# Norm-tile double buffering, DMA turning of four local tiles, output weights signalled in pairs, and a pipelined second norm in an eight-core transformer layer

**Profile.** One profiled execution on the slowest core, in us unless ns is written; L12 is line 12 of the kernel. 1 busy time (PEld: TensorE's weight loads), 2 busy tenths in 40 slices (PEclk: granted clock), 3 DMA queues, 4 the chain that ended last, 5 costly groups with the idle time before them and its releaser, 6 DMA issues.

```text
span 2186.7 us, 29052 instructions; the slowest of 8 cores (2117.8 to 2186.7 us)
## 1 busy us (share of the span) xinstructions
PE 1942.4 (89%) x9880; PEld 827.7 (38%) x10070; DVE 1314.2 (60%) x1816; ACT 638.9 (29%) x888; POOL 56.6 (3%) x96
## 2 busy tenths in 40 slices
PE   2758798978978798889959899999999999999998
PEld 2323233323323233333324444444444444444443
DVE  5736566756656566666315656666588886344646
ACT  2424454545434444445633321111100000000000
POOL 0000000000000000000100000000000000000000
PEclk9879899999989899999979999999999999999999
DMA  9586678787678878785464489999799994547725
GB/s 233 135 138 131 182 175 198 200 196 174 182 178 204 139 190 200 188 214 129 75 166 154 154 296 334 331 338 332 263 315 322 324 341 170 192 136 249 259 69 212
DMA packets 234142, 460.19 MB, mean 210 GB/s; under 512 B 157712, under 2 KB 157968, under 8 KB 193936
## 3 DMA queue, kind: packets, MB, share of 16 engines
q1 hardware_dynamic: 223440, 421.09, 62.4%
q0 software_dynamic: 10560, 37.23, 10.7%
HBM read 437.69 MB, written 16.78 MB: 208 GB/s over the span
## 4 chain that ended last, share of the span: by engine, by line
PE 68%; DMA 16%; DVE 7%; SPq 3%; issue 3%; ACT 2%; another core or an unknown queue 1%; DVEq 0%; POOL 0%; ACTq 0%; POOLq 0%
PE pT L454 8%; PE pSA L586 7%; PE pG L454 7%; DMA XS<-w_t 7%; PE pSB L586 7%; DMA AB<-MID 4%; PE pDN L586 3%; PE pAV L586 3%; PE pT L586 3%; PE pG L586 3%; SPq L1138 3%; PE pAV L492 3%; PE pSA L606 2%; PE pSB L606 2%; PE pDN L496 2%
## 5 line engine op out<-in xcount | busy, mean ns | idle before, releaser
L964 ACT ACTIVATE MID<-pSA,BIA 128x1024 bf16<-128x1024 f32 x212 | 222.1, 1047 | 435.9 <-PE pSA L474 303.6
L454 PE MATMUL pG<-XA,WQS 128*128 128x512 bf16 x967 | 236.9, 382 | 3.6 <-issue 2.3
L454 PE MATMUL pT<-XA,WQS 128*128 128x512 bf16 x909 | 220.1, 380 | 5.8 <-DVE MID L660 2.7
L964 ACT ACTIVATE MID<-pSB,BIA 128x1024 bf16<-128x1024 f32 (+1 forms) x212 | 207.4, 978 | 0.0
L669 DVE TENSOR_REDUCE AS<-XA 128x1 f32<-128x2048 f32 x88 | 199.3, 2278 | 0.0
L586 PE MATMUL pSA<-MID,WQS 128*128 128x512 bf16 x721 | 164.1, 383 | 7.3 <-DVE XA L764 6.5
L496 PE MATMUL pDN<-MID,ONB 128*64 128x512 bf16 (+3 forms) x848 | 156.3, 370 | 0.0
L492 PE MATMUL pAV<-MID 128*64 128x512 bf16 (+1 forms) x600 | 114.2, 380 | 41.5 <-DVE MID L681 30.1
L586 PE MATMUL pSB<-MID,WQS 128*128 128x512 bf16 x659 | 147.8, 379 | 0.7
L454 PEld LDWEIGHTS pG<-XA,WQS 128*128 128x128 bf16 x1008 | 92.1, 98 | 131.4 <-issue 34.5
L454 PE MATMUL pG<-AB,WQS 128*128 128x512 bf16 x217 | 70.1, 476 | 74.9 <-DMA AB<-MID 73.8
(11 more groups left out here) (231 smaller groups left out, 2738.5 us busy)
## 6 DMA issues: line engine op xcount, KB each, us to landing
XA<-w_t SPq DMA_DIRECT2D x151, 1024.0 KB, 9.6
XS<-w_t SPq DMA_DIRECT2D x69, 1024.0 KB, 7.9
AUX<-w_t SPq DMA_DIRECT2D x44, 1024.0 KB, 6.3
XS<-x_glob SPq DMA_DIRECT2D x28, 1024.0 KB, 6.2
AUX<-x_glob SPq DMA_DIRECT2D x28, 1024.0 KB, 5.9
WQS<-wk_t POOLq DMA_DIRECT2D x16, 512.0 KB, 11.9
XA<-x_glob SPq DMA_DIRECT2D x8, 1024.0 KB, 6.0
r<-XA SPq DMA_DIRECT2D x8, 1024.0 KB, 4.3
```

The costliest lines, as they stand in the source:

```text
L454: i = t.matmul(pF[g.index % 2], w[:, dc * 128:(dc + 1) * 128], x, start=(dc == 0), stop=(dc == NDC - 1))
L964: a.activation(EX3(n)[:, :, s.o:512], pS3[n % 2][:, :, s.o:512], AF.Exp, bias=(bg_c if s.p == 15 else bl_c)(s.qc, s.kt), scale=0.125).then ...
```

**Timings so far.**

- median of 3 runs: 2191.84 us (2187.87 to 2203.52)
- profiled execution: 2188.2 us; span of its slowest core 2186.7 us
- spans of the 8 cores: 2117.8 to 2186.7 us
- TensorE matmul busy: 1942.4 us, 89% of the span
- VectorE busy: 1314.2 us, 60%
- ScalarE busy: 638.9 us, 29%
- DMA: 460.19 MB in packets, mean 210 GB/s

**Task.**

```python
def _quantize(w):
    gamma = jnp.mean(jnp.abs(w))
    return jnp.clip(jnp.round(w / (gamma + EPS)), -1.0, 1.0)
...
q = jnp.einsum('blh,ph->blp', hidden_states, Wq) ...   # k, v likewise; rope on q, k
out_local = sliding_window_attention_blockwise(ql, kl, vl, WINDOW)    # 30 heads
out_global = global_attention(qg, kg, vg)                             # 2 heads
...
return jnp.einsum('blp,hp->blh', out, Wo) + bo
...
hidden = jax.nn.sigmoid(_bitlinear(x, w1)) * _bitlinear(x, w2)
return _bitlinear(hidden, w3)
...
x = x + _layernorm(attn(_layernorm(x)))     # x: 8192 x 2048
x = x + _layernorm(ffn(_layernorm(x)))
```

**Change tried.** Normalised global tiles alternate between two buffers, XLT[0] and XLT[1] (a new tile XL2), each with its own count, and their stats and norms stand at earlier blocks of the plan, with the abs steps ahead of them. Local tiles 8 to 11 are normalised inside pair 0 and turned by DMA rather than by TensorE; pair 0's first attention block no longer waits for them. The initial loads are reordered, the first weight loads come later, and kg/vg of the first four global tiles move behind three groups of pair 1. Output weights are counted by twos, and the first six output groups run with the weight tile as the outer loop. The second norm's steps for tile tc-1 are interleaved with the bias adds of tile tc; TensorE turns tile tc-1 one whole row tile after its output product.

```diff
     names = [("v", 0, 0), ("k", 0, 0), ("q", 0, 0), ("k", 0, 1), ("v", 0, 1)]
...
     names += [("q", 15, 0), ("kg", -2, 0), ("vg", -2, 0), ("q", 0, 1), ("k", 0, 2),
-              ("v", 0, 2), ("q", 15, 1), ("kg", -1, 0), ("vg", -1, 0),
-              ("kg", 0, 0), ("vg", 0, 0)]
+              ("v", 0, 2), ("q", 15, 1), ("kg", -1, 0), ("vg", -1, 0)]
     for p in range(1, NPAIR):
-        names += [("q", p, 0), ("k", p, 0), ("v", p, 0), ("k", p, 1), ("v", p, 1),
-                  ("q", p, 1), ("k", p, 2), ("v", p, 2)]
+        names += [("q", p, 0), ("k", p, 0), ("v", p, 0)]
+        if p == 1:
+            names += [("kg", 0, 0), ("vg", 0, 0)]
+        names += [("k", p, 1), ("v", p, 1), ("q", p, 1), ("k", p, 2), ("v", p, 2)]
         if p < NBLK:
             names += [("kg", p, 0), ("vg", p, 0)]
...
-    points = [(0.0, 0.0)] + [(base[p] + 2.2, 10.0 * p + 6.0) for p in range(1, 14)]
+    points = [(0.0, 0.0), (4.0, 3.2)] + [(base[p] + 2.2, 10.0 * p + 6.0) for p in range(1, 14)]
...
         if p == 0:
-            for i in range(4):
-                at += [(2 * i, "stat", i), (2 * i + 2, "norm", i)]
-        if p < 13:
-            t = 4 * p + 4
-            at += [(9, "stat", t), (11, "norm", t), (11, "stat", t + 1),
-                   (13, "norm", t + 1), (13, "stat", t + 2), (15, "norm", t + 2),
-                   (15, "stat", t + 3), (17, "norm", t + 3)]
-        if p:
-            for i in ((4, 6, 8) if p < 5 or p > 12 else (4, 5, 6, 8)):
+            at += [(0, "lnorm", 8), (0, "lstat", 10), (1, "lnorm", 9), (1, "lstat", 11),
+                   (2, "lnorm", 10), (3, "lnorm", 11)]
+            at += [(4, "stat", 0), (4, "stat", 1), (6, "norm", 0), (6, "norm", 1),
+                   (8, "stat", 2), (8, "stat", 3), (9, "norm", 2), (10, "norm", 3)]
+        else:
+            for i in ((6, 7, 8) if p == 1 else (0, 2, 4) if p < 5 else (0, 2, 4, 5)):
                 if na < NFC:
                     at.append((i, "abs", na))
                     na += 1
+        if p < 13:
+            t = 4 * p + 4
+            c = {0: 4, 1: 2}.get(p, 0)
+            at += [(c + 7, "stat", t), (c + 8, "stat", t + 1), (c + 9, "norm", t),
+                   (c + 10, "norm", t + 1), (c + 11, "stat", t + 2), (c + 12, "norm", t + 2),
+                   (c + 12, "stat", t + 3), (c + 13, "norm", t + 3)]
+        at.sort(key=lambda u: u[0])
...
-        XLT = MID[:, 14336:16384]
+        XLT = [MID[:, 14336:16384], XL2[:]]
...
-        PXLT = [XLT, AB[:, 32768:34816]]
...
-        l_cg, l_wo, l_bo = dcount("l_cg"), dcount("l_wo"), dcount("l_bo")
-        m_g = dcount("m_g")
+        l_cg, l_bo, l_id = dcount("l_cg"), dcount("l_bo"), dcount("l_id")
+        l_wo = [dcount("l_wo%d" % k) for k in range(8)]
+        m_g, m_l = [dcount("m_g0"), dcount("m_g1")], [dcount("m_l0"), dcount("m_l1")]
...
                     if kind == "kg" and p >= 0:
-                        t.wait_ge(*m_g.at(4 * p + 3))
+                        t.wait_ge(*m_g[0].at(4 * p + 2))
+                        t.wait_ge(*m_g[1].at(4 * p + 3))
+                    if g == FIND["q", 0, 1]:
+                        t.wait_ge(*m_l[0].at(10))
+                        t.wait_ge(*m_l[1].at(11))
...
-            t.wait_ge(*l_c.at("all"))
-            for tt in range(12):
+            t.wait_ge(*l_id.at("all"))
+            for tt in range(8):
                 t.wait_ge(*v_ln.at(("xlt", "l", tt)))
                 if tt >= 2:
                     t.wait_ge(*a_tr.at(("l", tt - 2)))
                 for k in range(16):
                     i = t.transpose(pS16[tt % 2][:, k * 128:(k + 1) * 128],
-                                    PXLT[tt % 2][:, k * 128:(k + 1) * 128], IDE[:])
+                                    XLT[tt % 2][:, k * 128:(k + 1) * 128], IDE[:])
                 i.then_inc(*t_tr.up(("l", tt)))
-                if tt == 5:
-                    t.wait_ge(*a_tr.at(("l", 3)))
-                    for g in BEFORE[:2]:
-                        for dc in range(NDC):
-                            product(g, dc)
-                if tt >= 9:
-                    t.wait_ge(*a_tr.at(("l", 7)))
+                if tt in (5, 6):
                     for dc in range(NDC):
-                        product(BEFORE[tt - 7], dc)
+                        product(BEFORE[tt - 5], dc)
+            t.wait_ge(*a_tr.at(("l", 7)))
+            for g in BEFORE[2:]:
+                for dc in range(NDC):
+                    product(g, dc)
             for b in range(NBLOCK):
-                if b == 0:
-                    t.wait_ge(*a_tr.at(("l", 11)))
...
-            t.wait_ge(*v_gam.at(("sum", 0)))
-            t.matmul(pG[:, 0:1], ONE, ASR(0), start=True, stop=True).then_inc(*t_gam.up(0))
...
-            t.wait_ge(*l_wo.at("all"))
+            def wo_product(g, pc):
+                tc, hs = divmod(g, 4)
+                return t.matmul(banks[g % 6], attn_fm(pc)[:, tc * 128:(tc + 1) * 128],
+                                wo_t(pc)[:, hs * 512:(hs + 1) * 512],
+                                start=(pc == 0), stop=(pc == 15))
+
             t.wait_ge(*v_nrm.at(len(RUNS) - 1))
-            for tc in range(8):
-                for hs in range(4):
-                    g = tc * 4 + hs
-                    if g >= 6:
-                        t.wait_ge(*v_wo.at(("add", g - 6)))
-                    for pc in range(16):
-                        m = t.matmul(banks[g % 6],
-                                     attn_fm(pc)[:, tc * 128:(tc + 1) * 128],
-                                     wo_t(pc)[:, hs * 512:(hs + 1) * 512],
-                                     start=(pc == 0), stop=(pc == 15))
-                    m.then_inc(*t_wo.up(g))
-                    if hs == 0 and tc >= 2:
-                        if tc == 2:
-                            t.wait_ge(*a_gam.at(0))
-                        transposes2(tc - 2)
+            for pc in range(16):
+                if pc % 2 == 0:
+                    t.wait_ge(*l_wo[pc // 2].at("all"))
+                for g in range(6):
+                    m = wo_product(g, pc)
+                    if pc == 15:
+                        m.then_inc(*t_wo.up(g))
+            t.wait_ge(*v_gam.at(("sum", 0)))
+            t.matmul(pG[:, 0:1], ONE, ASR(0), start=True, stop=True).then_inc(*t_gam.up(0))
+            for g in range(6, 32):
+                t.wait_ge(*v_wo.at(("add", g - 6)))
+                for pc in range(16):
+                    m = wo_product(g, pc)
+                m.then_inc(*t_wo.up(g))
+                if g % 4 == 3:
+                    if g == 7:
+                        t.wait_ge(*a_gam.at(0))
+                    transposes2(g // 4 - 1)
...
             for i, (n, th) in enumerate(up_order):
-                if i == 1:
-                    transposes2(6)
+                if i == 3:
+                    transposes2(7)
                 if i == 4:
-                    transposes2(7)
                     t.wait_ge(*v_tr.at(("f", 7, 1)))
...
+            def local_stat(tt):
+                v.wait_ge(*l_p[tt % 4].at(tt))
+                stat(pstage[tt % 4], tt % 2, ("l", tt))
+
+            def local_norm(tt):
+                if tt >= 10:
+                    v.wait_ge(*m_l[tt % 2].at(tt - 2))
+                elif tt >= 2:
+                    v.wait_ge(*t_tr.at(("l", tt - 2)))
+                norm(pstage[tt % 4], tt % 2, XLT[tt % 2], ("l", tt))
+
+            for tt in range(10):
+                local_stat(tt)
+                if 1 <= tt <= 8:
+                    local_norm(tt - 1)
+                if tt == 8:
+                    rope(BEFORE[1])
+            rope(BEFORE[2])
+            rope(BEFORE[3])
             v.wait_ge(*l_c.at("all"))
-            for tt in range(13):
-                if tt < 12:
-                    v.wait_ge(*l_p[tt % 4].at(tt))
-                    stat(pstage[tt % 4], tt % 2, ("l", tt))
-                if tt:
-                    if tt >= 3:
-                        v.wait_ge(*t_tr.at(("l", tt - 3)))
-                    norm(pstage[(tt - 1) % 4], (tt - 1) % 2, PXLT[(tt - 1) % 2], ("l", tt - 1))
-                if tt in (7, 11, 12):
-                    rope(BEFORE[{7: 1, 11: 2, 12: 3}[tt]])
...
                         absum(stage[q % 2], x, l_s[q % 2].at(q), x)
+                    elif kind == "lstat":
+                        local_stat(x)
+                    elif kind == "lnorm":
+                        local_norm(x)
                     elif kind == "stat":
                         q = PLACE[kind, x]
                         v.wait_ge(*l_s[q % 2].at(q))
                         stat(stage[q % 2], x % 2, ("g", x))
                     else:
                         q = PLACE["stat", x]
-                        v.wait_ge(*(m_g.at(x - 1) if x else t_tr.at(("l", 10))))
-                        norm(stage[q % 2], x % 2, XLT, ("g", x))
+                        v.wait_ge(*(m_g[x % 2].at(x - 2) if x >= 2 else m_l[x].at(x + 10)))
+                        norm(stage[q % 2], x % 2, XLT[x % 2], ("g", x))
...
```

(121 more changed lines are left out.)

**Outcome.** The kernel now needs 2.8% less time.

The changed kernel takes 2122.65 us (median of 4 runs, 2118.93 to 2146.96) where the kernel before takes 2194.49 us beside it: a ratio of 0.9715, 95% interval 0.9666 to 0.9764 (the two medians alone give 0.967). The profiled execution takes 2123.64 us.

The account below looks back on a forecast made before the run. TensorE was taken to bound the kernel, held up by late tiles; 60 us in pairs, 17 at the start, 16 for output weights and 5 for the second norm sum to 98 us off 2191.84: about 2094 us, range 2050 to 2145.

Parts of the forecast that it names:

- the wait for turned tiles: Ahead of kg groups: TensorE stands 73.8 us in 12 waits of up to 11.7 us; most should go.
- the output weights: Output product: TensorE waits 14.5 us for the last weight; six groups running as weights arrive should gain 16 us.
- the start: Before and early in attention: four local tiles no longer stand ahead, the stretch from 110 to 164 us fills; 17 us.
- the wait for normalised tiles: Ahead of attention: TensorE's waits of 25.6 us should shorten once four local tiles no longer come first.
- the pairs: Attention: two buffers and earlier norms remove most of 73.8 us of TensorE waits, clock follows; counted as about 60 us.
- the DMA share of 0.83: In stretches where TensorE waits: the same bytes must pass in less time, so about 60 us and not 74.
- The prediction's way to the other side: All 13 pairs: loads behind blocking turns come later, some 3 us more wait each, start not gained; 2225 us, chance 0.05.
- the second norm: Output part: pipelining this norm gives perhaps 5 us.

**Why the prediction was right in the direction and too large.**

**Main cause of the gain.** The gain has three parts: the start, attention, and the output product with the weights it waits for. On the mean core they are 18, 9 and 12 us; of the 64.6 us between the spans of the two slowest cores (core 2 before, core 0 after, one execution each), 19.7, 43.5 and 1.4 us. So the largest part on the slowest core, whose time counts, is attention. Before the change each core lost a different amount waiting, ahead of the kg groups (the key products of the global heads), for the x tiles that DMA has to turn for them: 41 to 74 us. From 250 us on all 74 of these waits, on 8 cores, ended with the landing of a pair's fourth turn, which came 13.4 us after its issue in the median. The change put the four norms of a pair into blocks 9 to 13 instead of 11 to 17, with the w1 sums ahead of them; the fourth turn now lands after 7.4 us, and the waits are zero on all 8 cores after pair 1. Attention took 953 to 1022 us by core before and takes 975 to 985 us now.

With the steps of pairs 2 to 12 put back to their old blocks, and everything else kept, the kg waits returned (37 us in the mean, 39 us before the change), the fourth turn landed after 13.6 us, the mean core's attention was back at 989 us, and the ratio to the kernel before went from 0.9715 to 0.9795. So the place of the steps ends the kg waits, but by the ratios it is worth some 17 us of the 72 us between the medians, with intervals that overlap (0.9700 to 0.9890 against 0.9666 to 0.9764). The slowest core's attention came back to 1004 us and not to 1022 us; why is not shown. The start was not tried by itself, but the first attention matmul comes at 68 to 70 us on all 8 cores where it came at 86 to 89 us.

**What the prediction had right.** It named the wait for turned tiles as what holds TensorE and said that the earlier blocks would take it away. For the output weights it gave 16 us; with all 16 tiles awaited together again the stage took 15.2 us longer. For the start it gave 17 us, and it was 18 us on the mean core, but not where it looked: the wait for normalised tiles that it wanted shorter (25.6 us on the slowest core) is still 24.3 us. What fell ahead of attention is TensorE's own work, with 8 tiles to turn and not 12 (33.5 us busy instead of 38.8, mean of the cores), and its other waits there (12 us instead of 26). So the step was right and the row was not, and that the figure was met is in part luck.

**Where it was mis-sized: the pairs.** It put 60 us on them, and reckoned that only the DMA share of 0.83 would keep something back. The kg waits went altogether after pair 1, but the slowest core gained 43.5 us and the mean core 9 us. The DMA share is not the reason: at the same 0.83 the engines moved 201 GB/s instead of 182 (600 to 750 us). What the sum left out is that other waits of TensorE, nearly all on VectorE, took the place. In pairs 2 to 12 (mean of the cores) the kg wait fell from 3.5 us a pair to zero, while the waits for the diagonal masks, for the emptying of pAV (the accumulator of the value products) and for the rotary step (L672) rose from 2.9 us to 5.5 us together. Pair 2, which had no kg wait before, shows it best: TensorE waited 0.3 us in it at a granted clock of 1.00, and waits 6.1 us at 0.97 now, so that it takes 62.8 us instead of 55.0. Pairs 5 to 12 come from 66.5 us only to 63.4 us.

VectorE works in order and stands in front of loads in either kernel: between 250 and 960 us it waited 96 us for w1 tiles, 15 us for x_glob (the rows of x for the global heads) and 23 us for turns before (mean of the cores), and waits 54, 72 and 0 us after. That the old waits for w1 cost less because little on TensorE hung behind them is argued from the order of the plan, not tried. The new ones lie ahead of the diagonal masks. One such place, VectorE, the SP queue (SPq) and TensorE in pair 8 of the slowest core of the changed kernel (start us, us, what; in brackets the idle time before it):

```profile
663.93 1.33 DVE L648 TENSOR_SCALAR MID<-XS,SM 128x2048 bf16<-128x2048 f32 x1
...
665.35 1.32 SPq L1181 DMA_TRANSPOSE AB<-MID  x1
...
666.72 1.29 SPq L1136 DMA_DIRECT2D XS<-x_glob  x1
...
668.11 5.21 SPq L1181 DMA_TRANSPOSE AB<-XL  x1
...
673.36 0.57 SPq L1136 DMA_DIRECT2D AUX<-x_glob  x1
...
673.61 2.47 DVE L640 BATCH_NORM_STATS2 BNL<-XS 128x6 f32<-128x512 f32 x4 [3.21 <-DMA XS<-x_glob]
...
679.46 1.34 DVE L648 TENSOR_SCALAR MID<-XS,SM 128x2048 bf16<-128x2048 f32 x1
...
680.72 2.46 DVE L640 BATCH_NORM_STATS2 BNL<-AUX 128x6 f32<-128x512 f32 x4
...
683.47 0.42 DVE L693 TENSOR_TENSOR MID<-MID,TRI 128x256 bf16<-128x256 bf16 x2
...
683.84 0.41 PE L504 MATMUL pAV<-MID 128*64 128x512 bf16 x2 [3.27 <-DVE MID L693]
```

The norm at 663.93 is the last to read XS. The next load of XS stands behind a turn in the queue and is issued at 666.72, and VectorE wants it before it is there: 3.21 us idle. A rope, a norm and a stat follow, and only then the mask, for which TensorE has stood 3.27 us.

This load is that of a pair's third tile, and in all 80 cases looked at (pairs 2 to 11, 8 cores) VectorE comes too early for it, by 4.4 us in the mean; before the change it was 1.2 us. The load takes about as long as before (7.0 us to landing, 6.5 us before), and both plans issue it two blocks ahead. But VectorE now runs the pair's first two norms nearly back to back (starts 1.4 us apart, 7.2 us before) and reaches the third tile 2.4 us after the issue of its load instead of 5.7 us (medians). The Trainium skill, DMA: Bandwidth & Descriptors, Rules for kernel authors, says to issue a DMA early and to wait for it late; the trace agrees, since the same two blocks hid nearly all of this load before and left 4.4 us of it open after.

That it is these loads, and not the bytes as such, two runs tell apart that each cut about 4 MB a pair from the DMA (201 to 140 and 146 GB/s). With the w1 loads cut, pairs 2 to 12 stayed at 62.8 us; with the x_glob loads cut, they fell to 59.2 us and the whole to 2076.12 us, a ratio of 0.9510. My first theory, that one stat before the mask was to blame, did not hold: moved one block later it freed the masks (43 to 15 us) and held the next instruction that TensorE needs, the emptying of pAV (14 to 48 us). Whether the x_glob loads come late because they are issued late or because they take long is not told apart: with fewer bytes they also landed sooner (3.4 us for the third tile). Of the last 4 us between 59.2 us and the 55.0 us of pair 2 before the change, 2.9 us are waits of TensorE on VectorE that are left; no run takes these away.

The prediction's way to the other side, to which it gave 0.05, held a part of this: loads that stand behind turns in the queue, at some 3 us more wait in each pair. VectorE's waits for x_glob did grow, from 15 to 72 us, and the load of a pair's second tile took 9.2 us to land where it took 6.1 us (medians). (Its 2225 us is not the sum of its terms: 13 times 3 us more than 2191.84 us is 2231 us, or 2210 us with the 21 us of the output part kept.)

**Where it was mis-sized: the output part.** It had 16 us for the weights and 5 us for the second norm; the part from the end of attention to the end of the up products fell by 12.4 us on the mean core and by 1.4 us between the slowest cores. The pipelined norm gave little of it: with the weights awaited together and the new norm kept, the part took 764.6 us against 761.8 us before the change, and from the first output product on, after a wait for the weights that was 4.3 us longer, 738.4 us against 740.0 us. So it shows 1.6 us at most where the sum had 5. The up products, from which the change takes the turns of one row tile, took 610 to 619 us by core against 614 us; in the other runs with the same code for them they took 610 us in the mean. The slowest core of the profiled execution had the 619 us, which is why it gained so little here; what held it is not known.

**What the second buffer did.** With one buffer for all global tiles and the new blocks the ratio was 0.9713, the same: VectorE then waits for the turn (78 us) rather than for the load. The Trainium skill, Perfetto Trace Analysis, Optimization Strategy, says that a gap that repeats on the engine that should be saturated can mean too few buffers; no run here bears that out for this buffer, since TensorE's gap ahead of kg repeated with two buffers and the old blocks (37 us in the mean) as with one (39 us).

**What to carry to other kernels.**

When the time is that of the slowest core, look at what each core loses: a wait whose length differs from core to core (here 41 to 74 us) is worth its longest case, and the mean core may gain little. When a step is moved earlier on an in-order engine, look at what its own operands need there: a load issued two blocks ahead was 1.2 us late before and 4.4 us after, and now stood ahead of what the bottleneck engine wants. Moving one late step helps nothing if the next needed instruction stands behind the same wait.

**What was not expected of the hardware.**

Some DMA turns hold their queue several times as long as others. In the kernel after (median in the middle, ns):

```profile
L1181 SPq DMA_TRANSPOSE AB<-MID x28: 1315/1764/5133, 111.4 to 933.3; - x28
L1181 SPq DMA_TRANSPOSE AB<-XL x28: 1971/5251/15469, 116.7 to 938.2; - x28
```

Turns from the second buffer, a pair's second and fourth, keep the issuing queue for 5.25 us in the median instead of 1.76 us, and the load behind them is issued that much later (668.11 to 673.36 in the timeline above). The second buffer is not the cause. In the kernel before, with one buffer, the fourth turn held the queue for 5.9 us and landed after 13.4 us, the first and third for 1.4 us and after 4.4 us (medians, pairs 2 to 11, 8 cores). Nor is it enough that another turn is under way: the second turn there was issued 1.3 us behind one and held the queue for 1.9 us. What decides is open.
